# Dense mixing matrices by DMA during the recurrence; recurrence, output projection and Fourier transform in one block, with the gate product laid out by tokens

## What was changed

- `y_gate` changes its layout from [q, token, image] to [q, image, token]. The 128 tokens of one image that a projection matmul loads are then contiguous, and the pieces that VectorE and GpSimd write and read during the recurrence have a stride of 256 elements between images.
- Projection and transform move behind the recurrence's last step in the same block and are interleaved image by image, the transform six images behind. The layernorm is finished for four images at a time. Five clock-keeping matmuls stand before the wait for the last gate products.
- The dense mixing matrices, with the bias as a 97th row, are made on the host and loaded in 72 pieces of 97 x 384 elements: 52 during the recurrence, one for every four steps, into tiles that only earlier layers use and that are now one allocation; 20 more during projection and transform. `spec_all` gets a row of ones, so that one matmul adds the bias.
- The mixing's block loses the spreading (L1262), the copy of the spectrum (L1352), the bias matmul (L1313), its clock-keeping matmuls and the eight bias transfers. Eight transfers of zeros during the recurrence go too.

```diff
+def finish_group_start(dve, s, tiles, n, base, sem, var_ready):
+
+    mean_even, mean_odd = s.raw[:, tiles, 1], s.raw[:, tiles, 4]
+    diff, var, quarter = (s.tmp[:, j, tiles] for j in range(3))
+    dve.tensor_tensor(diff, mean_even, mean_odd, ALU.subtract).then_inc(sem, 1)
+    dve.tensor_tensor(s.mean[:, tiles], mean_even, mean_odd, ALU.add).then_inc(sem, 1)
+    dve.tensor_tensor(var, s.raw[:, tiles, 2], s.raw[:, tiles, 5], ALU.add).then_inc(sem, 1)
+    dve.wait_ge(sem, base + 3)
+    dve.scalar_tensor_tensor(quarter, diff, 0.25, diff, ALU.mult, ALU.mult).then_inc(sem, 1)
+    dve.tensor_scalar(var, var, 1.0 / n, LN_EPS, ALU.mult, ALU.add).then_inc(sem, 1)
+    dve.tensor_scalar(s.mean[:, tiles], s.mean[:, tiles], 0.5, None, ALU.mult).then_inc(sem, 1)
+    dve.wait_ge(sem, base + 6)
+    dve.tensor_tensor(var, var, quarter, ALU.add).then_inc(var_ready, 1)
+
+
+def finish_group_end(dve, s, tiles, base, sem, dev_ready, group):
+    dve.wait_ge(dev_ready, group + 1)
+    dve.reciprocal(s.rstd[:, tiles], s.tmp[:, 3, tiles]).then_inc(sem, 1)
+    dve.wait_ge(sem, base + 7)
...
-        state_sum, y_gate = (arena[0:C, q * 2 * TOK * IMAGES:(q + 1) * 2 * TOK * IMAGES].rearrange("p (q t b) -> p q t b", q=2, b=IMAGES)
-                           for q in range(2))
+        state_sum = arena[0:C, 0:2 * TOK * IMAGES].rearrange("p (q t b) -> p q t b", q=2, b=IMAGES)
+        y_gate = arena[0:C, 2 * TOK * IMAGES:4 * TOK * IMAGES].rearrange("p (q b t) -> p q t b", q=2, b=IMAGES)
...
+        dead_early = sb("dead_early", [P, 9 * MIX_COLS])
+        taken = [0]
+
+        def early(n):
+
+            taken[0] += n
+            return dead_early[:, taken[0] - n:taken[0]]
+
+        ema = early(2 * 2 * P).rearrange("p (a b n) -> p a b n", a=2, b=2)
...
+        steps = FREQS // FSTEP
+        PIECES = 4
+        places = ([dead_early[:, j * MIX_COLS:(j + 1) * MIX_COLS] for j in range(9)]
+                  + [scratch[:, 0:MIX_COLS], scratch[:, MIX_COLS:2 * MIX_COLS], work[:, 1, 0:MIX_COLS], work[:, 0, 0:MIX_COLS]])
+        x_flat = x_norm_t[:, :, :].rearrange("p t b -> p (t b)")
+        width = MIX_COLS // PIECES
+        mix_place = [place[0:C + 1, q * width:(q + 1) * width] for place in places for q in range(PIECES)]
+        FREE_IN_RECURRENCE = len(mix_place)
+        mix_place += [x_flat[0:C + 1, q * width:(q + 1) * width] for q in range(10)]
+        mix_place += [gru_w[0:C + 1, q * width:(q + 1) * width] for q in range(6)]
+        FREE_BEHIND_STATES = len(mix_place)
+        mix_place += [scratch[0:C + 1, 2 * MIX_COLS + q * width:2 * MIX_COLS + (q + 1) * width] for q in range(2)]
+        mix_place += [arena[0:C + 1, 14976 + q * width:14976 + (q + 1) * width] for q in range(2)]
+        mix_loaded = sem("mix_in_recurrence"), sem("mix_behind_recurrence")
+
+        def load_mix(sp, n, signal):
+
+            sp.dma_start(mix_place[n], A["mix_full"][:, n * width:(n + 1) * width]).then_inc(signal, 16)
+
+
+        out_done, added = sem("go_out"), sem("go_added")
+        OUT_BANK = bank[0:4]
+        s_sum, s_var, s_dev = sem("ft_sum"), sem("ft_var"), sem("ft_dev")
+        rows_ready, spec_done, placed_spec = sem("ft_rows"), sem("ft_spec"), sem("ft_placed")
+        shift_ready, s_stats = sem("ft_shift"), sem("ft_stats")
+        SP_BANK = bank[4:6]
+        TEAM = 4
+        GROUP_TILES = TEAM * HALVES
+        lag_rows, lag_spec = TEAM + 1, TEAM + 2
+        state_slots = last_slots[-1][0] + 1
...
                 recurrence(pe, step, turns=2 * stride)
 
+                pe.wait_ge(gate_ready, TOK // 4)
+                pe.wait_ge(loaded["mix"], counts["mix"])
+                keep_clock(pe, bank[7], zeros, 5)
+                pe.wait_ge(y_ready, state_slots)
+                for k in range(IMAGES + lag_spec):
+                    if k < IMAGES:
+                        at_least(pe, added, k - 3)
+                        for h in range(HALVES):
+                            for q in range(2):
+                                op = pe.matmul(OUT_BANK[k % 4][:, h * C:(h + 1) * C], y_gate[:, q, h * P:(h + 1) * P, k],
+                                               gru_out[0:C, q, :], start=(q == 0), stop=(q == 1))
+                        op.then_inc(out_done, 1)
+                    if k >= lag_spec:
+                        i = k - lag_spec
+                        pe.wait_ge(rows_ready, i + 1)
+                        at_least(pe, placed_spec, i - 1)
+                        for h in range(HALVES):
+                            op = pe.matmul(SP_BANK[i % 2][0:C, 0:SPEC], rows[i % 2][:, h, :], dft[:, h, :], start=(h == 0), stop=(h == 1))
+                        op.then_inc(spec_done, 1)
+
+            @block.sync
+            def _(sp):
+                sp.dma_start(spec_all[C:C + 1, :], A["plane_one"]).then_inc(cleared, 16)
+                for n in range(FREE_IN_RECURRENCE):
+                    sp.wait_ge(saved, 4 * (n + 1))
+                    load_mix(sp, n, mix_loaded[0])
+                sp.wait_ge(cleared, 16)
+                sp.wait_ge(mix_loaded[0], 16 * FREE_IN_RECURRENCE)
+                sp.wait_ge(loaded["mix"], counts["mix"])
+                sp.wait_ge(out_done, 1)
+                for n in range(FREE_IN_RECURRENCE, FREE_BEHIND_STATES + 2):
+                    load_mix(sp, n, mix_loaded[1])
+                sp.wait_ge(out_done, IMAGES)
+                for n in range(FREE_BEHIND_STATES + 2, len(mix_place)):
+                    load_mix(sp, n, mix_loaded[1])
+                sp.wait_ge(mix_loaded[1], 16 * (len(mix_place) - FREE_IN_RECURRENCE))
+
             @block.scalar
...
+                act.preload_act_table(ACT.Sqrt)
+                for k in range(1, IMAGES + lag_spec + 1):
+                    if k <= IMAGES and k % TEAM == 0:
+                        team = k // TEAM - 1
+                        tiles = slice(team * GROUP_TILES, (team + 1) * GROUP_TILES)
+                        act.wait_ge(s_var, team + 1)
+                        act.activation(stats.tmp[:, 3, tiles], stats.tmp[:, 1, tiles], ACT.Sqrt).then_inc(s_dev, 1)
+                    if k > lag_spec:
+                        i = k - lag_spec - 1
+                        act.wait_ge(spec_done, i + 1)
+                        for q in range(2):
+                            op = act.activation(spec[:, :, 1 + q, i], SP_BANK[i % 2][0:C, q * FREQS:(q + 1) * FREQS],
+                                                ACT.Copy, scale=cols[:, F1_G:F1_G + 1])
+                        op.then_inc(placed_spec, 1)
 
...
+                dve.tensor_scalar(dc_shift[:, :], cols[:, F1_B:F1_B + 1], float(SIDE), None, ALU.mult).then_inc(shift_ready, 1)
+                for k in range(IMAGES + lag_rows):
                     if k < IMAGES:
                         dve.wait_ge(out_done, k + 1)
                         two = x[:, k * 2:k * 2 + 2, :]
                         dve.tensor_tensor(two, OUT_BANK[k % 4][:, 0:2 * C].rearrange("p (t c) -> p t c", c=C), two, ALU.add)\
                            .then_inc(added, 1)
-                    if k >= 1:
+                    if 1 <= k <= IMAGES:
                         dve.wait_ge(added, k)
                         for h in range(2):
...
+                            op = dve.bn_stats(stats.raw[:, (k - 1) * 2 + h, :], x[:, (k - 1) * 2 + h, :])
+                        if k % TEAM == 0:
+                            team = k // TEAM - 1
+                            op.then_inc(s_stats, 1)
+                            dve.wait_ge(s_stats, team + 1)
+                            finish_group_start(dve, stats, slice(team * GROUP_TILES, (team + 1) * GROUP_TILES), C,
+                                               7 * team, s_sum, s_var)
+                    if k >= lag_rows:
+                        i = k - lag_rows
+                        if i % TEAM == 0:
+                            team = i // TEAM
+                            tiles = slice(team * GROUP_TILES, (team + 1) * GROUP_TILES)
+                            finish_group_end(dve, stats, tiles, 7 * team, s_sum, s_dev, team)
+                        at_least(dve, spec_done, i - 1)
                         for h in range(HALVES):
...
+                            t = i * HALVES + h
+                            op = dve.tensor_scalar(rows[i % 2][:, h, :], x[:, t, :], stats.mean[:, t:t + 1],
+                                                   stats.rstd[:, t:t + 1], ALU.subtract, ALU.mult)
                         op.then_inc(rows_ready, 1)
...
+                    if k > lag_rows + 1:
+                        i = k - lag_rows - 2
+                        dve.wait_ge(placed_spec, i + 1)
+                        dve.tensor_scalar(spec[:, :, 0, i], spec[:, :, 2, i], -1.0, None, ALU.mult)
...
-        full_w = [place.rearrange("p (f o) -> p f o", o=C)
-                  for place in (scratch[:, 0:w_cols], scratch[:, w_cols:2 * w_cols], work[:, 1, 0:w_cols])]
-        spec_step = work[:, 0, 0:3 * FSTEP * PLANES].rearrange("p (j s) -> p j s", j=3)
...
```

(142 more changed lines are left out.)

47 lines of the change are left out of this document (10 added, 37 removed).

## What the kernel has to compute

```python
# layer 2, on h = layernorm(x): four GRU chains over the 256 tokens
def step(hprev, gxt):
    gh = hprev @ whh.T + bhh
    r = sigmoid(gxt[:, :h] + gh[:, :h])
    z = sigmoid(gxt[:, h:2*h] + gh[:, h:2*h])
    n = tanh(gxt[:, 2*h:] + r * gh[:, 2*h:])
    return (1 - z) * n + z * hprev
...
x = x + (gated sum of the chains' states) @ w_out.T      # "projection"

# layer 3, on h = layernorm(x)
F = rfft2(h)                       # 16 x 9 = 144 frequencies, "transform"
G = relu(F @ w1[f] + b1[f])        # per frequency; w1[f]: 8 blocks of 12 x 12, "mixing"
x = x + irfft2(G)                  # "inverse transform"
x = x + mlp(layernorm(x))
```

## Baseline

| | us |
|---|---|
| device time, median of 3 runs | 1113.66 (1112.57 to 1115.05) |
| profiled execution, its own time | 1112.74 |
| its span in the profile | 1111.0 |

### One profiled run, no edit

One profiled execution on the slowest core, in us unless ns is written; L12 is line 12 of the kernel. 1 busy time (PEld: TensorE's weight loads), 2 busy tenths in 40 slices (PEclk: granted clock), 3 DMA queues, 4 the chain that ended last, 5 costly groups with the idle time before them and its releaser, 6 DMA issues. The chain is left out here.

```text
span 1111.0 us, 48581 instructions
## 1 busy us (share of the span) xinstructions
PE 1006.2 (91%) x21310; PEld 733.8 (66%) x21310; DVE 605.7 (55%) x2174; ACT 489.0 (44%) x1518; POOL 308.4 (28%) x710
## 2 busy tenths in 40 slices
PE   5999999898888897899999999999999998897898
PEld 4999867466666574666666666666666665864556
DVE  6444753589998435344444444445544544368541
ACT  1212554477777545344444444344444444044253
POOL 1000011378888210111111111233333333105320
PEclk9999999999999997899999999999999999579999
DMA  6600000000000001200000000000000000041101
GB/s 223 166 1 2 1 15 1 1 2 3 2 2 2 1 1 33 46 5 4 5 4 5 4 4 5 4 5 4 4 5 4 4 5 5 1 64 37 30 15 43
DMA packets 14139, 21.43 MB, mean 19 GB/s; under 512 B 9110, under 2 KB 11592, under 8 KB 13416
## 3 DMA queue, kind: packets, MB, share of 16 engines
q1 hardware_dynamic: 13172, 16.04, 6.0%
q10 hardware_dynamic: 756, 2.28, 0.5%
HBM read 14.97 MB, written 1.57 MB: 15 GB/s over the span
## 5 line engine op out<-in xcount | busy, mean ns | idle before, releaser
L1009 PE MATMUL bank<-gru_wx,x_norm_t 128*16 128x96 f32 x4096 | 155.1, 248 | 3.8 <-issue 3.8
L1123 DVE TENSOR_TENSOR scratch<-scratch,bank 128x96 f32<-128x96 f32 x256 | 65.0, 254 | 145.2 <-ACT scratch L1082 138.8
L1082 ACT ACTIVATE scratch<-bank 128x96 f32<-128x96 f32 x256 | 64.3, 251 | 180.2 <-PE bank L1015 180.2
L1015 PE MATMUL bank<-gru_wh,scratch 128*16 128x96 f32 x4096 | 136.5, 250 | 0.8 <-DVE scratch L1130 0.4
L1015 PE MATMUL bank<-gru_wh,work 128*16 128x96 f32 x4096 | 136.9, 250 | 0.0
L1015 PEld LDWEIGHTS bank<-gru_wh,scratch 128*16 128x16 f32 x4096 | 74.6, 95 | 61.5 <-DVE scratch L1130 58.3
L1130 DVE TENSOR_TENSOR scratch<-bank,work 96x64 f32<-96x64 f32 x256 | 56.4, 220 | 94.6 <-PE bank L1061 94.6
L1055 PE MATMUL bank<-pick,scratch 128*32 128x64 f32 x1536 | 80.3, 231 | 27.2 <-DVE scratch L1123 18.2
L1055 PEld LDWEIGHTS bank<-pick,scratch 128*32 128x32 f32 x1536 | 39.1, 108 | 91.9 <-DVE scratch L1123 91.4
L1009 PEld LDWEIGHTS bank<-gru_wx,x_norm_t 128*16 128x16 f32 x4096 | 96.0, 97 | 4.1 <-issue 4.1
L1015 PEld LDWEIGHTS bank<-gru_wh,work 128*16 128x16 f32 x4096 | 78.0, 96 | 25.6 <-issue 0.5
(11 more groups left out here) (149 smaller groups left out, 1938.8 us busy)
## 6 DMA issues: line engine op xcount, KB each, us to landing
arena<-in_mix_b SPq DMA_DIRECT2D x8, 216.0 KB, 9.2
arena<-arena SPq DMA_DIRECT2D x36, 48.0 KB
arena<-in_x_nat ACTq DMA_DIRECT2D x4, 384.0 KB, 4.8
x<-in_x_win SPq DMA_DIRECT2D x1, 1536.0 KB
out_x<-x SPq DMA_DIRECT2D x8, 192.0 KB, 1.9
arena<-in_blank SPq DMA_DIRECT2D x5, 288.0 KB, 6.0
mix_w<-in_mix_w SPq DMA_DIRECT2D x1, 1296.0 KB, 12.9
gru_wih<-in_gru_wih SPq DMA_DIRECT2D x2, 432.0 KB, 5.0
```

The source lines that it names most:

```text
L1009: pe.matmul(out[32 * c:32 * c + IMAGES, :], x_norm_t[:, s if c < 2 else TOK - 1 - s, :], gru_wx[:, c, gate * C:(gate + 1) * C], start=True ...
L1015: op = pe.matmul(out[32 * c:32 * c + IMAGES, :], state[:, c, :], gru_wh[:, c, gate * C:(gate + 1) * C], start=start, stop=stop, skip_group ...
L1082: act.activation(reset, R_PS, ACT.Sigmoid).then_inc(factors_ready, 1)
L1123: dve.tensor_tensor(gated, reset, N_PS, ALU.mult).then_inc(gated_ready, 1)
```

## Expected

The stages behind the recurrence, 90 us run one after the other, were taken to lie wholly on the path to the end. Gains of 16 + 15 = 31 us, less 2 us for strides, gave 1085 us, range 1075 to 1099.

## On the chip

Slower: a run takes 5.6% more time than it did.

| | before | changed |
|---|---|---|
| device time, median, us | 1113.12 (4 runs) | 1175.33 (4 runs, 1174.95 to 1176.45) |
| ratio, with its 95% interval | | 1.056 (1.054 to 1.058) |
| profiled execution: time, span, us | 1112.74, 1111.0 | 1176.45, 1174.7 |

The account below looks back on a forecast made before the run.

Parts of the forecast that it names:

- the loads have room: Merged projection and transform block: the last 20 matrix pieces, 3 MB, fit beside it, with no wait counted.
- Projection and transform in one block: After the recurrence: interleaved, the block ends about 40 us after 951, mixing having started 57 us after: 16 us gained.
- with or without the contiguous layout: Projection: five extra matmuls bridge about 4 us idle, giving full clock in either layout, 28.1 us to about 15.
- Mixing: Mixing stage: without spreading the matrices, 33 us falls to 18, being 15.6 us of matmuls plus drain: 15 us gained.
- The recurrence: Recurrence steps with gate pieces: no slack, so any cost of strides on GpSimd and VectorE lengthens 60 steps; 2 us off.

## Afterwards

### Why the prediction was wrong

The forecast was 1085 us, 28 us faster; measured were 1175.33, 62 us slower than 1113.12.

**The main cause: the new transfers have 97 rows, and run on one DMA engine.** The prediction put the wait for them at nothing: it said in passing that the loads have room and that the last 20 pieces, 3 MB, fit beside projection and transform. It gave no rate; 3 MB in the 40 us that it gave that block asks for 75 GB/s (an estimate from these two numbers). This is the step that failed. In the changed kernel they ran at 25 GB/s with a DMA share of 0.07, took 5.9 us each, and held up the mixing for 88 us, in 84 of which no engine computed. With 15 rows of zeros added to each piece, 112 rows, they ran at 281 GB/s, the wait fell to 1.6 us and the kernel took 1089.86 us: 85.5 us less than the changed kernel, and 22 less than the one before. With 106 rows, whose largest divisor up to 16 is 2, they ran at 50 GB/s and the kernel took 1120.75 us in one run.

The Trainium skill states the rule on the page "DMA: Bandwidth & Descriptors", in the section "Why a DMA increments its semaphore by 16 and not by 1": the slowest dimension of both sides is divided over the largest number of engines, 16 at most, that divides it. It gives 1, 2 and 16 for 97, 106 and 112 rows; the three DMA shares measured, 0.07, 0.13 and 0.88, agree with 1/16, 2/16 and nearly all. That the bias was put into the matrices as row 97 and the rows were not padded is thus what cost the time; it saved one small matmul a step.

**Projection and transform in one block: right, with the reason half wrong.** Forecast was a gain of 16 us from the projection's first matmul to the mixing's. With the transfers out of the way (112 rows) it was 56.8 us before and 37.3 after, a gain of 19.5. The prediction held that the five clock-keeping matmuls (on zeros, to keep TensorE busy while it waits) bring back the full clock "with or without the contiguous layout". With the old layout of the gate product and all else kept, this stretch took 48.4 us: the strided weight loads took about 310 ns at either level of the clock, against 192 for contiguous ones at the full clock and 333 at half of it, and the granted clock fell to 0.50 (1.2 of 2.4 GHz) while TensorE was busy without a break. With the contiguous layout but without those matmuls the stretch took 43.0 us, with the clock at 0.50 at the start of the projection (kernel: 1094.5 us instead of 1089.9). The full gain needs both. The profile before the change held a warning: TensorE was never idle within the projection, yet the clock stayed at 0.50 for all its 28 us, so work of this form did not bring it back there.

**Mixing: right for TensorE, wrong for the path.** Forecast was a gain of 15 us. The matmuls did shrink as said, from 33 us to 15 (112 rows, 989.2 to 1004.3). But the next stage needs their results moved to other partitions, 36 transfers of 48 KB. Before, these were hidden behind the spreading of the matrices: they were issued from 1009.4 to 1041.6 us, while the mixing ran from 1007.6 to 1040.5. Now they take 24 to 25 us, at 70 to 76 GB/s, and the inverse transform waits for them: 26 us instead of 16. From the mixing's first matmul to the one behind the inverse transform it was 48.4 us before and 41.4 after, a gain of 7. With half of the transfers left out, so that half of the results never arrive, the inverse transform took 15.75 us again and the kernel 1077.35 us instead of 1089.86. The term was mis-sized by the length of a neighbour that the old bottleneck had covered. In a profiled run with two issuers instead of one the last transfer came no earlier, so more issuing alone did not help there; as two of that kernel's four runs were 5 us shorter, whether issue or transfer is the limit stays open.

**The recurrence: the net was right by chance.** The prediction took off 2 us for the strided pieces, as there is no slack in such a step. From first to last step the recurrence grew by 1.7 us (501.8 to 503.5, 112 rows). Two effects are in it. With the old layout and all else kept it took 496.5 us, so the strides cost 7.0 us: GpSimd's piece takes 532 ns instead of 451, VectorE's 404 instead of 289, and each of the 64 steps with a piece 2.06 us instead of 1.94. So the term for the strides, 2 us, was mis-sized, while its reason, that such a step has no slack, holds. On the page "SBUF — State Buffer", in its section on the DMA port swizzle, the Trainium skill says that accesses which leave a 16-byte line each time are penalised. A stride of 256 elements leaves it each time, and these numbers agree; so does the strided weight load at the full clock, with 310 ns instead of 192. Against the 7.0 us, the kernel before has a hole of 3.8 us on TensorE in its fourth step, just behind its eight transfers of zeros (209 GB/s for some 10 us), and that step and the next take 6.4 and 2.8 us instead of 1.9 each, or 5.3 us more. The kernels without these transfers don't show it. That the transfers make it was not tried.

The terms close for the 112-row kernel: 19.5 + 7.0 - 1.7 = 24.8 us, against spans of 1111.0 and 1085.9. What separates it from the forecast of 16 + 15 - 2 = 29 us is chiefly the mixing's term, 7 instead of 15; the block gained 3.5 us more than forecast. What separates the changed kernel from it is the row count.

### What to carry to other kernels

A transfer is costed with its rows, not only its bytes: look at the row count's largest divisor up to 16 before adding a bias row, and pad to a multiple of 16, which the 112 rows show. Moving the odd row by itself is another way, not tried here. A low DMA share with all engines idle, at 1/16 or a small multiple, is the sign to look for. And when a stage's bottleneck is taken away, price what ran beside it unseen, transfers first: it is the next bottleneck.

### What the runs showed of the hardware

- Transfers from HBM to SBUF in rows of 1536 bytes ran at 25 GB/s with 97 rows each (DMA share 0.07, one engine), at 50 with 106 (0.13, two) and at 281 with 112 (0.88, all).
- A float32 weight load of 96 x 128 took 192 ns contiguous at a granted clock of 1.00 and 333 ns at 0.50; with a stride of 16 elements it took about 310 ns at both. With the strided loads the granted clock fell to 0.50 although TensorE had no idle time.
- A strided VectorE product of 96 x 128 took 404 ns instead of 287, a GpSimd one 532 instead of 451.
- Transfers of 48 KB within SBUF, from 128 partitions to 8 in rows of 384 bytes, took SyncE 0.61 us each to issue and ran at about 70 GB/s in total, from one issuing engine or, in the one execution profiled, from two.
